# Level decays moved to the vector engine, half-width inverse products and a third bank of scores in a two-layer transformer kernel

## The diff under test

Attention: the scores get three PSUM banks in place of two; the turned maxima and the turned output share one bank, with waits between them; the turning of the output moves from the start of a slot to the middle of its merged order. Shared expert: the routed rows are gathered, weighted, gated and added to x two sets ahead of the shared product's end, and only the shared part is added behind it. Scan: the decay of kx at each level moves from GpSimd to VectorE (behind the decay of kpq, ahead of the running totals); the masked write into `nm` at the three levels with blocks of 16 and more moves from VectorE to ScalarE as plain copies of sub-blocks; Y and Z are made at half their width, only the columns that aren't zero, in place; v is transposed into a bank of its own and copied by ScalarE, and VectorE adds it to the residual, where TensorE had accumulated both and ScalarE had copied the sum.

The diff, cut to its core:

```diff
@@ -489,10 +489,12 @@
         rinv = sb("rinv", [P, 4, 2])
         zeros = sb("zeros", [P, D])
         ps = lambda n: ctx.enter_context(nc.psum_tensor("a_ps" + n, [P, D], F32))
-        psS = [ps("S0"), ps("S1")]
+        psS = [ps("S0"), ps("S1"), ps("S2")]
+        NS = len(psS)
         psT = [ps("T0"), ps("T1")]
         psO = [ps("O0"), ps("O1")]
-        psM, psX = ps("M"), ps("X")
+        psX = ps("X")
+        psM = psX
         sem = lambda n: Signal(ctx, nc, "a_" + n).sem
         s_const, s_made, s_zero = sem("constants"), sem("constants_made"), sem("zeros_made")
         s_in = [sem(f"pair_loaded{i}") for i in range(2)]
...
@@ -529,8 +531,8 @@
 
 
             def slot(it, i, stages=(0, 1, 2, 3)):
-                todo = [(i - 3, "ev"), (i - 3, "ot")] * (3 in stages) + [(i - 1, "mt")] * (1 in stages)
-                todo += merged([(i, scores(i))] * (0 in stages) + [(i - 2, values(i - 2))] * (2 in stages))
+                todo = [(i - 3, "ev")] * (3 in stages) + [(i - 1, "mt")] * (1 in stages)
+                todo += merged([(i, scores(i))] * (0 in stages) + [(i - 2, values(i - 2))] * (2 in stages) + [(i - 3, [("ot",)])] * (3 in stages))
                 turn = it
                 if not isinstance(it, int):
                     reg = eng.alloc_register(f"a_turn{i}")
...
@@ -625,10 +627,14 @@
                 w = keys(i, qb, c)
                 if n == 0 and g == 0:
                     pe.wait_ge(s_in[b], (it + i // PER) * LOADS + LOADS)
-                pe.wait_ge(s_mx.sem, s_mx.of(it, i, n - 2))
+                if n >= NS:
+                    pe.wait_ge(s_mx.sem, s_mx.of(it, i, n - NS))
+                elif not (isinstance(it, int) and it == 0 and i == 0):
+                    total = 8 * chunks(i - 1)
+                    pe.wait_ge(s_mx.sem, s_mx.of(it, i - 1, total - 1 - (total - 1 - n) % NS))
                 q = (4 * g + qb) * P
                 last = c == chunks(i) - 1
-                to = psS[n % 2]
+                to = psS[n % NS]
                 ins = pe.matmul(to[:, 0:w], q0[:, b, j, q:q + P], k0[:, b, j, c * D:c * D + w], start=True, stop=not last)
                 if last:
                     ins = pe.matmul(to[:, w - P:w], mask[:, :], idb[:, :], start=False, stop=True)
...
@@ -637,6 +643,8 @@
             def mt(it, i):
                 pe.wait_ge(s_mp.sem, s_mp.of(it, i))
                 pe.wait_ge(s_mr.sem, s_mr.of(it, i - 1))
+                if not (isinstance(it, int) and it == 0 and i < 3):
+                    pe.wait_ge(s_o.sem, s_o.of(it, i - 3))
                 for qb in range(4):
                     ins = pe.matmul(psM[0:6, qb * P:(qb + 1) * P], mp[:, i % 2, qb, :, :].rearrange("p e j -> p (e j)"), idb[:, :], start=True, stop=True)
                 ins.then_inc(s_mt.sem, 1)
...
@@ -670,6 +678,8 @@
             def ot(it, i):
                 pe.wait_ge(s_ev.sem, s_ev.of(it, i))
                 pe.wait_ge(s_o.sem, s_o.of(it, i - 1))
+                if not (isinstance(it, int) and it == TURNS - 1 and i + 2 >= PER):
+                    pe.wait_ge(s_mr.sem, s_mr.of(it, i + 2))
                 for qb in range(4):
                     ins = pe.transpose(psX[:, qb * P:(qb + 1) * P], oS[:, i % 2, qb * P:(qb + 1) * P], K.ident[:, :])
                 ins.then_inc(s_ot.sem, 1)
...
@@ -1340,17 +1350,24 @@
 
         @block.vector
         def _(dve):
+            def routed(n):
+
+                dve.wait_ge(s_yg[n % 4], 32 * (n // 4 + 1))
+                cd.done(dve.tensor_scalar(y[:, n % 2, :], yg[:, n % 4, 0, :], K.cw[:, 0, n:n + 1], None, ALU.mult))
+                cd.settle(dve)
+                dve.scalar_tensor_tensor(y[:, n % 2, :], yg[:, n % 4, 1, :], K.cw[:, 1, n:n + 1], y[:, n % 2, :], ALU.mult, ALU.add).then_inc(s_r, 1)
+                dve.wait_ge(s_r, n + 1)
+                cd.done(dve.tensor_tensor(y[:, n % 2, :], y[:, n % 2, :], K.gates[:, 0, 1, :], ALU.mult))
+                cd.settle(dve)
+                cd.done(dve.tensor_tensor(K.x[:, n, :], K.x[:, n, :], y[:, n % 2, :], ALU.add))
+                cd.settle(dve)
+
             def combine(n):
                 t = n % TPB
-                dve.wait_ge(s_yg[n % 4], 32 * (n // 4 + 1))
-                dve.tensor_scalar(y[:, n % 2, :], psY[t][:, :], K.gate[:, n:n + 1], None, ALU.mult).then_inc(s_e, 1)
+                dve.scalar_tensor_tensor(y[:, n % 2, :], psY[t][:, :], K.gate[:, n:n + 1], K.gates[:, 0, 1, :], ALU.mult, ALU.mult).then_inc(s_e, 1)
                 dve.wait_ge(s_e, n + 1)
-                for j in range(2):
-                    cd.done(dve.scalar_tensor_tensor(y[:, n % 2, :], yg[:, n % 4, j, :], K.cw[:, j, n:n + 1], y[:, n % 2, :], ALU.mult, ALU.add))
-                    cd.settle(dve)
-                cd.done(dve.tensor_tensor(y[:, n % 2, :], y[:, n % 2, :], K.gates[:, 0, 1, :], ALU.mult))
+                cd.done(dve.tensor_tensor(K.x[:, n, :], K.x[:, n, :], y[:, n % 2, :], ALU.add))
                 cd.settle(dve)
-                dve.tensor_tensor(K.x[:, n, :], K.x[:, n, :], y[:, n % 2, :], ALU.add).then_inc(s_x, 1)
 
             for n in range(TBN * NSET + 1):
                 tb, u = n // NSET, n % NSET
...
@@ -1367,6 +1384,9 @@
                             dve.wait_ge(s_y, n)
                         for t in ([0], [1], [2, 3])[i]:
                             combine((tb - 1) * TPB + t)
+                    if tb < TBN and u == NSET - 2 and i < 2:
+                        for t in ([0, 1], [2, 3])[i]:
+                            routed(tb * TPB + t)
             cd.restart(dve)
 
 
...
@@ -1935,6 +1958,10 @@
             for t in which:
                 eng.dma_start(X[:, j, t, :, :], A["kda_scr"][bass.ds(c, 1), j * G:(j + 1) * G, :, t, :].rearrange("c a p n -> p (c a) n")).then_inc(sem, 16)
 
+        def first(a, i):
+
+            return a.rearrange("p (n t s) -> p n t s", t=2, s=LEVELS[INV[i]])[:, :, 0, :]
+
         block = ctx.block(nc)
 
...
@@ -2017,9 +2044,8 @@
                 else:
                     pe.wait_ge(s_T.sem, s_T.of(m * (NB - 1) + i - 1))
                     pe.wait_ge(s_TT.sem, s_TT.of(m * NB + i - 1))
-                T = Tm[:, :, :] if i else TM0[:, j % 2, :, :]
                 for h in range(G):
-                    ins = pe.matmul(psB[0][:, h, :], nm[:, j, h, 0, :], T[:, h, :], start=True, stop=True)
+                    ins = pe.matmul(psB[0][:, h, 0:HP], nm[:, j, h, 0, :], first(Tm[:, j % 2, h, :], i), start=True, stop=True)
                 ins.then_inc(s_Y.sem, 1)
 
             def b_z(m, c, j, i):
@@ -2028,8 +2054,10 @@
                     pe.wait_ge(s_TT.sem, s_TT.of(m * NB - 1))
                 T = TT[:, j % 2, :, :] if i else TB0[:, j % 2, :, :]
                 for h in range(G):
-                    lhs, rhs = (T[:, h, :], Y[:, h, :]) if i < NB - 1 else (Y[:, h, :], T[:, h, :])
-                    ins = pe.matmul(psB[1][:, h, :], lhs, rhs, start=True, stop=True)
+                    if i < NB - 1:
+                        ins = pe.matmul(psB[1][:, h, 0:HP], T[:, h, :], Y[:, h, :], start=True, stop=True)
+                    else:
+                        ins = pe.matmul(psB[1][0:HP, h, 0:HP], Y[:, h, :], T[:, h, HP:], start=True, stop=True)
                 ins.then_inc(s_Z.sem, 1)
 
             def b_t(m, c, j, i):
...
             def c_r(m, c, j):
-                pe.wait_ge(s_S.sem, s_S.of(m - NQ))
+                pe.wait_ge(s_S.sem, s_S.of(m - 1))
+                for h in range(G):
+                    ins = pe.transpose(psU[:, h, :], X[:, j, 3, h, :], K.ident[:, :])
+                ins.then_inc(s_Vp.sem, 1)
                 pe.wait_ge(s_kp.sem, s_kp.of(m * (NL + 1) + NL))
                 pe.wait_ge(s_or.sem, s_or.of(m - 1))
                 for h in range(G):
-                    pe.matmul(psR[:, h, :], X[:, j, 3, h, :], K.ident[:, :], start=True, stop=False)
-                    ins = pe.matmul(psR[:, h, :], kpq[:, j, 0, h, :], St[:, j * G + h, :], start=False, stop=True)
+                    ins = pe.matmul(psR[:, h, :], kpq[:, j, 0, h, :], St[:, j * G + h, :], start=True, stop=True)
                 ins.then_inc(s_Rp.sem, 1)
 
             def c_u(m, c, j):
                 pe.wait_ge(s_R.sem, s_R.of(m))
+                pe.wait_ge(s_V.sem, s_V.of(m))
                 pe.wait_ge(s_TT.sem, s_TT.of(m * NB + NB - 1))
                 pe.wait_ge(s_S.sem, s_S.of(m - 1))
                 for h in range(G):
...
@@ -2097,6 +2128,18 @@
                 act.wait_ge(s_in[j].sem, c * 64 + 64)
                 act.wait_ge(s_kT.sem, s_kT.of(m - 1))
                 act.activation(kx[:, :, :], X[:, j, 0, :, :], ACT.Copy).then_inc(s_kc.sem, 1)
+
+            def a_level(m, c, j, l):
+                s = LEVELS[l]
+                if s < BLOCK:
+                    return
+                act.wait_ge(s_L.sem, s_L.of(m * (NL + 1) + l + 1))
+                after(act, K.idle, s_Lc.sem, s_Lc.of(m * (NL + 1) + l))
+                for p in range(P // (2 * s)):
```

(96 more changed lines are left out.)

## What the kernel has to compute

```python
# layer 0, attention (16 heads of 32)
scores = jnp.einsum('bhqd,bhkd->bhqk', q, k) / math.sqrt(D)
scores = jnp.where(causal, scores, -jnp.inf)
attn = jax.nn.softmax(scores, axis=-1)
op = jnp.einsum('bhqk,bhkd->bhqd', attn, v)
# layer 0, shared expert beside the routed ones
shared = jax.nn.sigmoid(x @ Wsg) * _swiglu(x, Sg, Su, Sd)
out = moe_out + shared
# layer 1, scan: one token
S = S * jnp.exp(gt)[..., :, None]
u = (vt - jnp.einsum('bhk,bhkv->bhv', kt, S)) * bt[..., None]
S = S + kt[..., None] * u[..., None, :]
ot = jnp.einsum('bhk,bhkv->bhv', qt, S)
```

## The kernel as it stood

| quantity | value |
|---|---|
| time, median of 3 | 5510.2 us (5501.58 to 5516.76) |
| the profiled execution: time / span | 5509.82 / 5508.1 us |
| TensorE (PE) busy, share of the span | 4634.6 us, 84% |
| VectorE (DVE) | 3082.7 us, 56% |
| ScalarE (ACT) | 1746.5 us, 32% |
| GpSimd (POOL) | 1843.5 us, 33% |
| attention, 600 to 900 us: PE, DVE, ACT, POOL busy | 253.87, 132.69, 123.82, 23.09 us |
| scan, 3400 to 3800 us: PE, DVE, ACT, POOL busy | 323.39, 269.11, 64.92, 239.08 us |
| scan, 4200 to 4600 us: PE, DVE, ACT, POOL busy | 322.78, 277.09, 66.23, 244.25 us |

### Profiler output for the unedited kernel

One profiled execution on the slowest core, in us unless ns is written; L12 is line 12 of the kernel. 1 busy time (PEld: TensorE's weight loads), 2 busy tenths in 40 slices (PEclk: granted clock), 3 DMA queues, 4 the chain that ended last, 5 costly groups with the idle time before them and its releaser, 6 DMA issues. The chain is left out here.

```text
span 5508.1 us, 73049 instructions
## 1 busy us (share of the span) xinstructions
PE 4634.6 (84%) x21219; PEld 2781.6 (50%) x21219; DVE 3082.7 (56%) x4996; ACT 1746.5 (32%) x3105; POOL 1843.5 (33%) x3382
## 2 busy tenths in 40 slices
PE   8958888887798999699999957878788888887877
PEld 4522222224464444444444446666666666666664
DVE  4454454433211111289999966666666666666654
ACT  2324434443232000288888821111111111111112
POOL 0000000001210000044444445565556665655550
PEclk9979999999899999799999968999999999999998
DMA  4251322305323000033333342222222222222221
GB/s 168 76 142 28 89 61 82 104 1 169 105 65 130 23 23 15 19 100 110 116 117 115 109 132 63 64 65 70 64 67 71 64 68 68 73 64 64 64 52 46
DMA packets 728995, 430.45 MB, mean 78 GB/s; under 512 B 171632, under 2 KB 677104, under 8 KB 727216
## 3 DMA queue, kind: packets, MB, share of 16 engines
q1 hardware_dynamic: 562112, 322.04, 20.3%
q10 hardware_dynamic: 158400, 78.66, 5.0%
q0 software_dynamic: 8240, 27.01, 1.6%
HBM read 241.21 MB, written 186.38 MB: 78 GB/s over the span
## 5 line engine op out<-in xcount | busy, mean ns | idle before, releaser
L2003 PE MATMUL d_psL<-d_kpq,d_kx 128*128 128x128 f32 x3072 | 471.5, 300 | 308.5 <-POOL d_kx L2170 259.7
L2003 PEld LDWEIGHTS d_psL<-d_kpq,d_kx 128*128 128x128 f32 x3072 | 402.4, 204 | 409.1 <-issue 272.0
L724 DVE TENSOR_REDUCE a_mx<-a_psS 128x1 f32<-128x512 f32 (+3 forms) x640 | 366.6, 607 | 406.7 <-PE a_psS L634 241.9
L1781 DVE SCALAR_TENSOR_TENSOR p_acc<-p_pre,p_cw,p_acc 128x512 f32<-128x512 f32 x576 | 557.9, 969 | 42.3 <-DVE p_acc L1781 3.3
L695 ACT ACTIVATE a_pT<-a_psT 128x512 f32<-128x512 f32 (+3 forms) x640 | 321.7, 531 | 300.9 <-PE a_psT L655 295.1
L2170 POOL TENSOR_TENSOR d_kx<-d_kx,d_tot 128x256 f32<-128x256 f32 x384 | 313.9, 817 | 248.4 <-PE d_psL L2003 186.3
L2240 DVE COPY_PREDICATED d_nm<-d_mT,d_psL 128x512 f32<-128x512 uint8 x448 | 389.9, 870 | 0.0
L612 POOL TENSOR_SCALAR_AFFINE_SELECT a_pT<-a_pT 128x128 f32<-128x128 f32 x256 | 73.9, 294 | 861.9 <-ACT a_pT L695 861.0
L2185 POOL TENSOR_TENSOR d_inv<-d_inv,d_tmp 32x14 f32<-32x14 f32 (+6 forms) x896 | 309.7, 346 | 70.2
L2183 POOL TENSOR_TENSOR d_tmp<-d_inv,d_blk 32x14 f32<-32x14 f32 (+6 forms) x896 | 315.0, 352 | 50.4
L632 PE MATMUL a_psS<-a_k,a_q 128*128 128x512 bf16 (+3 forms) x640 | 225.0, 367 | 98.3 <-DVE a_mx L724 54.0
(11 more groups left out here) (326 smaller groups left out, 9472.9 us busy)
## 6 DMA issues: line engine op xcount, KB each, us to landing
kda_scr<-p_ob SPq DMA_DIRECT2D x320, 256.0 KB, 2.6
d_X<-kda_scr ACTq DMA_DIRECT2D x300, 256.0 KB, 4.0
xs_scr<-a_zeros SPq DMA_DIRECT2D x17, 2048.0 KB, 17.0
nb_scr<-d_nm SPq DMA_DIRECT2D x64, 256.0 KB, 2.3
d_TM<-tm_scr SPq DMA_DIRECT2D x64, 256.0 KB, 3.0
d_TB<-tb_scr SPq DMA_DIRECT2D x64, 256.0 KB, 3.3
qk_scr<-q_parts SPq DMA_DIRECT2D x8, 1536.0 KB, 6.9
a_q<-qk_scr SPq DMA_DIRECT2D x48, 256.0 KB, 5.5
```

The costliest lines, as they stand in the source:

```text
L724: dve.tensor_reduce(mx[:, i % 2, j * 4 + qb, c:c + 1], psS[n % 2][:, 0:keys(i, qb, c)], AX, ALU.max).then_inc(s_mx.sem, 1)
L1781: ins = dve.scalar_tensor_tensor(acc[:, j0, :], src, cw[:, j0, bass.ds(h, 1), j], acc[:, j0, :], ALU.mult, ALU.add)
L2003: ins = pe.matmul(psL[(l + 1) % 2][:, h, :], (kx[:, h, :] if l else X[:, j, 0, h, :]), rhs, start=True, stop=True)
```

## On the chip

The edit saved 5.1% of the run time.

The kernel takes 5225.82 us (median of 4 runs, 5216.01 to 5233.7) against 5505.89 us for the kernel before in the same comparison: a ratio of 0.949, 95% interval 0.9463 to 0.9517. The profiled execution has a span of 5231.9 us against 5508.1 us, 276.2 us less.

The account below looks back on a forecast made before the run. The prediction took TensorE to set the scan's pace, by its work and fixed-order waits. Savings of 130 us in the scan, 40 in attention and 10 in the shared expert, 180 of 5510, gave 5330 us, 8 in 10 between 5215 and 5440.

Parts of the forecast that it names:

- TensorE waits 3.7 us a step for GpSimd's decay: Scan: TensorE idles 3.7 us a step ahead of level products for GpSimd's decay of kx; the change removes that wait.
- VectorE's sum of work hardly moves: Scan, VectorE: decays add 2.8 us, an addition 0.7 us; masked writes leaving take 2.6 us, halved operations save 2 us.
- about half the wait comes back as waits for VectorE: Scan: about half of the 3.7 us a step returns as TensorE waiting for VectorE, whose queue now carries every level.
- 2 us a step and 130 us in the scan: Scan: net saving of 2 us a step, 130 us over 64 steps.
- relief of VectorE pays for the added decays: Scan, VectorE: 2.6 us of masked writes gone and 2 us from halved operations offset 2.8 us of added decays.
- half-width products save TensorE under 1 us a step: Scan: six half-width products, each 0.95 us against 1.15 us, save TensorE under 1 us together.
- 40 us in attention: Attention: a third bank and the output turned in mid-slot return 40 us of some 50 us idle for maxima.
- 10 us in the shared expert: Shared expert: the tail loses three operations of some 0.68 us for each of four tiles; 10 us with waits ahead.
- the way to the other side: Scan: VectorE's queue costs 64 us against 50 us gained elsewhere; with a longer residual wait 5545 us; slower: chance 0.06.

## Afterwards

### Why the forecast came out, and where it was off

The main cause of the 280 us gain is that the decay of kx left GpSimd's queue, where it stood behind the block inversions. Moving it to VectorE, ahead of the running totals, and nothing else, took the kernel before from 5510.54 to 5285.31 us, and its scan from 2190.4 to 1969.0 us; the whole change has a scan of 1972.1 us. With it back on GpSimd in the whole change (and the totals ahead again, which its reads there need) the kernel took 5474.21 us. And with the decay still on GpSimd but the block inversions left out, the kernel took 5253.39 us; that run also brings the inverses sooner, so it shows that GpSimd's queue was the cost, but not how much of that fell on the decay. Some 57 us more of the gain lie in attention and the shared expert. A piece of the timeline before shows the hold; the level's product that the decay waits for ended at 4303.64 (start 4302.49, 1.15 us):

```profile
4303.81 0.80 POOL L2185 TENSOR_TENSOR d_inv<-d_inv,d_tmp 32x54 f32<-32x54 f32 x1
...
4304.68 0.29 POOL L2183 TENSOR_TENSOR d_tmp<-d_inv,d_blk 32x50 f32<-32x50 f32 x1
...
4305.04 0.28 POOL L2185 TENSOR_TENSOR d_inv<-d_inv,d_tmp 32x50 f32<-32x50 f32 x1
4305.40 0.25 POOL L2183 TENSOR_TENSOR d_tmp<-d_inv,d_blk 32x44 f32<-32x44 f32 x1
...
4305.73 0.27 POOL L2185 TENSOR_TENSOR d_inv<-d_inv,d_tmp 32x44 f32<-32x44 f32 x1
4306.27 0.63 POOL L2170 TENSOR_TENSOR d_kx<-d_kx,d_tot 128x256 f32<-128x256 f32 x1 [0.28 <-POOL d_inv L2185]
...
4307.12 2.07 PE L2003 MATMUL d_psL<-d_kpq,d_kx 128*128 128x128 f32 x8 [2.19 <-POOL d_kx L2170]
```

GpSimd works on the small operations of the inversion (`inv`, `tmp`) up to 4306.0, because they stand ahead in its program, and begins the decay 2.6 us late; TensorE idles 2.19 us for it ahead of the next level. The Trainium skill, "TensorE: Matmul & The Clock Gate", section "Architectural detail: the array is 16× 32×32, not 1× 128×128", calls the queues of VectorE and ScalarE strict FIFO, and GpSimd's strict FIFO in each of its cores. This trace agrees: the decay began 0.28 us after the operation ahead of it had ended, at 4306.27, though its level's product had ended at 4303.64.

Step by step:

- Forecast: TensorE waits 3.7 us a step for GpSimd's decay, and the move takes that wait away. Right, and the cause.
- Forecast: VectorE's sum of work hardly moves. Right in sum: 1020.6 us over 46.0 steps before and 1142.5 us over 50.5 after are 22.2 and 22.6 us a step. The terms were off both ways. The seven decays brought 3.3 us and not 2.8. The three masked writes that left took 0.7 us each, 2.1 and not 2.6, since the mean of 0.87 us had mixed short and long ones. The halved operations saved 1.6 us and not 2.
- Forecast: about half the wait comes back as waits for VectorE. More came back: 2.7 of 3.7 us a step.
- Forecast: 2 us a step and 130 us in the scan. This is the term that was mis-sized: it is 2.9 us a step, some 185 us over 64, and 218.3 us for the whole scan; the rest lies outside the 1500 us that were read, at the scan's start and end. The sum was built on one row, the wait for kx, which lost only 1.0 us. It left out what else hung on that queue and on the order of the work: the inverses' transfer landed too late by 1.2 us a step and after the change by 0.5 us (with the move alone there is no such wait), and 0.8 us of waits for masked writes and kpq no longer showed. The forecast had read GpSimd's queue as a delay for kx alone, not for the block inversions that the decays interrupt. It also gave no worth to the new place of the totals: with the move alone but the totals ahead as before, the kernel took 5340.57 us instead of 5285.31. There the waits were alike, 3.5 and 3.6 us a step, and TensorE's busy time differed, 27.00 and 26.06 us a step, at a granted clock of 0.95 and 0.98.
- Forecast: relief of VectorE pays for the added decays. It was not needed: the move alone leaves VectorE busy 1255.3 of 1500 us and its scan is as short. With the masked writes of the upper levels back on VectorE, the kernel took 5234.19 us against 5225.82 (scan 1973.5 against 1972.1 us); with full-width inverse products 5269.27 us. Inside the whole change half width is worth 37.5 us of scan, but the scan parts other than the move come to nothing together (1972.1 against 1969.0 us). Which part eats that gain was not isolated; the whole change waits 0.5 us a step for the placed inverses and the move alone does not, and its granted clock is the lower one, 0.95 against 0.98.
- Forecast: half-width products save TensorE under 1 us a step. The bound held, but the small saving isn't shown to be theirs: TensorE's busy time per step fell by 0.3 us, from 26.26 to 25.94, and with full-width products in the whole change it was 25.93 us.
- Forecast: 40 us in attention. Measured 42.8 us between the two traces. The phase had no run of its own, but the four kernels with the new attention took 869.6 to 877.8 us for it and the four with the old one 909.2 to 915.8 us. The size came out, the working only in part: the waits for maxima gave 34.9 us and the idle time ahead of the turned output 25.3 us, and 35.4 us came back ahead of the turned maximum, for which the forecast had no term. That nearly the forecast sum remains is luck in part.
- Forecast: 10 us in the shared expert. Measured 13.8 us; the same four kernels took 462.4 to 463.8 us for it, the others 477.6 to 478.0 us.
- Forecast, as the way to the other side: VectorE's queue holds every level product by a further microsecond, 5545 us. The sum counted one microsecond a step, though six level products of a step wait for a decayed kx, and its last 21 us came from no row. Nothing of it came: TensorE's idle time ahead of these products fell from 4.6 to 2.7 us a step.
- Forecast: 5330 us, between 5215 and 5440. It came to 5225.82 us, near the lower end, since the scan gave 88 us more than its term. That it lies inside is owed to the width of the range: the wait on which the sum was built gave half of what was counted, and waits that it did not count gave the rest.

### What to carry to other kernels

Before you price an operation on a busy engine, look at what stands ahead of it in that engine's program: a handover that TensorE waits for should not share an in-order queue with a long run of small operations. When such work leaves a queue, count both sides, the waits for the moved work and the waits for whatever it had been interrupting. Try the move alone before adding relief for the engine that receives it: here the most loaded VectorE gave the same scan as the relieved one. And set TensorE's busy time a step and its granted clock beside the waits: two orders with equal waits differed here by some 50 us.

### What the runs showed of the hardware

- VectorE's operations take longer beside GpSimd's. The decay of kpq at the first level takes 1333 ns where GpSimd's decay of kx runs beside it, and 694 ns once that has left. A total of 128x8 elements took 157 ns with the decay moved alone and the totals ahead, and 1230 ns with them behind, where GpSimd's product of q and k runs beside it; in the change it is 1281 ns. The Trainium skill's "SBUF — State Buffer", section "Who interferes with whom", says that a VectorE instruction with two SBUF inputs contends with a GpSimd instruction that reads SBUF; these rows agree. The first of them did not decide the time: in the kernel before without its block inversions the 1333 ns remained, and the kernel took 5253.39 us.
- The Trainium skill's "GPSIMD Engine Reference", section "Engine selection", puts GpSimd at about half VectorE's speed for elementwise work with two inputs. Here one decay of 128x256 took 813 ns against 465 ns, a ratio of 1.7, so the trace points the same way. The slower operation alone was no loss: in the kernel before without its block inversions one decay took 973 ns, and TensorE waited 1.5 us for kx in 1500 us.
- TensorE's four 64-column products with 128x128 weights still take 1.00 us against 1.15 us for 128 columns, and one column 1.05 us after and 0.95 us before; the eight weight loads beside them take 0.97 us. Only the last Z, whose weights are 64 wide as well, falls to 0.68 us, with loads of 0.54 us. That the loads set the pace fits these rows; no run tried it.
- After a long wait TensorE's granted clock sometimes falls. In the kernel before it idled 2.19 us up to 4307.12; from 4307.1 to 4309.2 us the granted clock was 0.50, the lower of its two levels (1.2 and 2.4 GHz), and the level's product took 2.07 us. Ahead of the same product nine steps earlier, at 4011.05, it also idled 2.19 us, the clock stayed at 1.00, and the product took 1.15 us.
